# One wait in place of four ahead of the row gathers of a two-layer graph attention block

## The chip, the cores and the metric

One core of one Trainium2 chip. The metric is the device time of one execution in microseconds, the median of several runs. A single profiled execution gives the span, the busy times and the timelines.

## What is computed

A block of a graph transformer over 6250 nodes of 256 features and 106250 directed edges: two layers of graph attention, a linear attention over all nodes, and a mixture of six experts, two for each node. The change is in the stage of the edges, which runs once for each layer. Cut to that:

```python
xp = (x @ W).reshape(-1, Hh, C)
alpha = a_src[src] + a_dst[dst] + a_edge
alpha = jax.nn.leaky_relu(alpha, NEG_SLOPE)
m = jax.lax.stop_gradient(jax.ops.segment_max(alpha, dst, num_segments=n_nodes))
ex = jnp.exp(alpha - m[dst])
denom = jax.ops.segment_sum(ex, dst, num_segments=n_nodes)
alpha = ex / (denom[dst] + 1e-16)
msg = xp[src] * alpha[:, :, None]
out = jax.ops.segment_sum(msg, dst, num_segments=n_nodes)
```

The edges are sorted by their destination. Each edge needs the row of its source node, which can be any row.

## The kernel before, in words

Each engine runs a program of its own, written out by hand; semaphores are the only order between engines. A first stage writes a table of one row for each node to memory, 276 floats wide: the 256 projected features, the 8 source scores, and 24 half-width pieces of the destination scores. `edges` (line 591) then works through the edges in 52 groups (`NG`) of 16 tiles (`GT`), a tile being 128 edges; this stage runs twice, for layer 0 and layer 1, with a joining stage between them.

The table's rows of a group's edges come in through sixteen gathers of GpSimd, one for each tile (`gather`, lines 702 to 710): an indirect DMA that fetches 128 rows by 128 indices. They land in `rows[q]`, of which there are two, `q` being the group's number modulo two. So the rows of group g + 2 go to the places of group g, and the place of tile k is free once message k of group g is made. That is what line 707 waits for, gather by gather. `msg` is raised by 32 ahead of all (line 899), so the first two groups pass without waiting; from then on gather k of group g + 2 waits for message k of group g.

VectorE makes the messages (`message`, line 742): the rows of one tile times that tile's probabilities, one instruction, and one count on `msg`. Its step for group g (line 866) makes the messages 0 to 15 of group g, and between them does the softmax of group g + 1 and the one-hot matrices of groups g to g + 2. The places between the messages are set by the number k in the step. The ones that matter here: behind message 4 stands `leaky` of group g + 1 (line 758), which waits at line 760 for all sixteen gathers of group g + 1, copies the indices of group g + 3 (line 756) and adds up the scores (lines 767 to 772); behind messages 7, 8, 10, 11 and 12 stand the pieces of the softmax. Until `leaky` has its rows, VectorE makes no further message. In the trace the index copy `e_idx` of line 756 is thus the first instruction behind that wait, and the first, second and third `e_msg` behind it are messages 5, 6 and 7 of the step.

TensorE turns scores and probabilities (`turn_alpha`, `turn_prob`), adds the messages up by one-hot matrices (`totals`, line 1087, `e_ps_sum`), and makes the destination scores of group g + 2 (`scores`, line 1055). ScalarE takes the sums away. SyncE loads, for each group, `relb` (line 674, the edges' distances spread over all partitions, 512 KB), `eattr` (line 676) and `mark` (line 681); a load of `relb` waits for TensorE's scores that were the last to use its place (line 673).

Of the kernel before, what the change touches and what calls it, by code (L numbers as in the profile page):

```python
# [590 lines left out]
def edges(nc, sb, pb, sem, v):  # L591
# [15 lines left out]
    with ExitStack() as ctx:  # L607
        def tmp(name, shape, dt=F32):
            return sb(f"e{layer}_{name}", shape, dt, ctx)
# [38 lines left out]
        msg = tmp("msg", [P, RM, F])  # L648
# [15 lines left out]
        s = {n: sem(f"e{layer}_{n}", ctx) for n in names}  # L664
# [4 lines left out]
        @block.sync  # L669
        def _(sp):  # L670
            def fetch(g, q, i):

                sp.wait_ge(s["scores"], g + 1)
                sp.dma_start(relb[:, q], v["rel_rows"][bass.ds(g * GT, GT), :].unsqueeze(0).broadcast_to((P, GT, P))
                             ).then_inc(s[f"rel{q}"], 16)
                sp.dma_start(eattr[:, q], v["edge_b"][:, bass.ds(g * 2, 2), :]).then_inc(s[f"eattr{q}"], 16)

            def fetch_marks(g, q):
                if not isinstance(g, int) or g >= 2:
                    sp.wait_ge(s["prob"], g - 1)  # L680
                sp.dma_start(mark[:, q], marks[bass.ds(g, 1)].rearrange("a k h e -> (a k h) e").rearrange("p (m e) -> p m e", m=2)
                             ).then_inc(s[f"mark{q}"], 16)

            def step(g, q, i):
                fetch(g, q, i)
                if not isinstance(g, int) or g >= 1:
                    fetch_marks(g - 1, 1 - q)

            for g in range(4):
                step(g, g % 2, g // 2)  # L690
                if g == 0:
                    sp.dma_start(dst_score[:], table[0:NP, F + H:TW].rearrange("(b p) f -> p b f", p=P)).then_inc(s["pieces"], 16)
            for i in range(2, NG // 2):
                for q in range(2):
                    step(2 * i + q, q, i)
            fetch_marks(NG - 1, 1)

        @block.gpsimd
        def _(pool):
            pool.sem_inc(s_on, 1)  # L700

            def gather(g, q):

                pool.wait_ge(s["idx"], g + 1)
                for k in range(GT):

                    pool.wait_ge(s["msg"], 16 * g + k + 1)
                    nc.gpsimd.indirect_dma_start(  # L708
                        out=rows[q][:, k, :], out_offset=None, in_=table[0:NP],
                        in_offset=bass.IndirectOffsetOnAxis(ap=idx[:, q, k:k + 1], axis=0)).then_inc(s[f"rows{q}"], 16)  # L710

            for i in range(0, NG // 2):
                for q in range(2):
                    gather(2 * i + q, q)
# [1746 lines left out]
```

## Time and profile before

| | |
|---|---|
| median of 3 runs | 2994.5 us (2994.15 to 2996.55) |
| the profiled execution | 2992.84 us, span 2991.0 us |
| busy in the span | PE 2385.3, DVE 2136.6, POOL 2023.6, ACT 1130.2 us |
| gathers of line 708 | 1664, busy 1587.7 us, first at 119.6, last at 2385.4 us |
| granted TensorE clock, mean | 0.837 |

PE is TensorE, DVE VectorE, POOL GpSimd, ACT ScalarE and SP SyncE. A group of rows gives busy time, the mean duration of one instruction, and the idle time of its engine just before, with what ended most of it; "issue" is idle time for which the profile shows nothing that was waited for. A timeline row gives start and duration in microseconds, engine, line, what is written and read, the count of merged instructions, and in brackets the idle time before it where there is any. A gather's row is the time in which GpSimd issues it; its data moves afterwards. `SPq` is SyncE's queue; its rows are the issue of a load.

### The profile page before, as it was taken

How to read it: one execution, taken by the hardware profiler on the slowest of the kernel's cores; microseconds unless marked ns; L12 is line 12 of the kernel's file. 1: busy time of each engine (PE TensorE's matmuls, PEld its weight loads, DVE VectorE, ACT ScalarE, POOL GpSimd, SP SyncE). 2: the span in 40 equal slices, each digit the busy share in tenths (PEclk: the TensorE clock that was granted, in tenths of full speed). 3: DMA queues.
4: the chain of work that ended last, by engine and by line, in shares of the span. 5: the costliest groups of instructions: out<-in, count | busy, mean ns of one | idle time of the engine just before them, and what ended most of it. 6: DMA issues, size and time to landing. Idle time of an engine off the chain costs nothing. (4 is left out here: it accounts for less than half of the span.)

```text
span 2991.0 us, 57920 instructions
## 1 busy us (share of the span) xinstructions
PE 2385.3 (80%) x15613; PEld 2034.8 (68%) x15614; DVE 2136.6 (71%) x6378; ACT 1130.2 (38%) x3915; POOL 2023.6 (68%) x2269
## 2 busy tenths in 40 slices
PE   6588888888988888857788778778777768499897
PEld 4466776777767776636677667677676646388786
DVE  7377877787777777617777778778777777666565
ACT  3234444444444444522333333333333346322222
POOL 4577777777777776367777777777777647166665
PEclk9678878898778888967877888788888869699999
DMA  8855656555656555145565655565556525445443
GB/s 254 213 154 166 172 153 170 168 164 167 171 154 174 160 170 139 48 139 163 172 178 166 175 171 172 168 180 168 173 164 176 142 83 197 128 151 163 125 121 90
DMA packets 282384, 475.56 MB, mean 159 GB/s; under 512 B 69125, under 2 KB 191645, under 8 KB 282117
## 3 DMA queue, kind: packets, MB, share of 16 engines
q0 software_dynamic: 96912, 288.68, 35.0%
q1 hardware_dynamic: 120884, 137.12, 15.0%
q10 hardware_dynamic: 64320, 46.56, 5.0%
q8 instruction: 124, 2.03, 0.3%
q14 instruction: 144, 1.17, 0.1%
HBM read 398.47 MB, written 75.78 MB: 159 GB/s over the span
## 5 line engine op out<-in xcount | busy, mean ns | idle before, releaser
L708 POOL DMA_INDIRECT e_rows<-table,e_idx x1664 | 1587.7, 954 | 562.1 <-issue 420.0
L1094 PE MATMUL e_ps_sum<-e_hot,e_msg 128*128 128x128 f32 x6656 | 1119.2, 327 | 78.0 <-DVE e_msg L749 77.0
L1094 PEld LDWEIGHTS e_ps_sum<-e_hot,e_msg 128*128 128x128 f32 x6656 | 996.3, 232 | 132.6 <-DVE e_msg L749 120.9
L946 ACT ACTIVATE acc<-e_ps_sum 128x256 f32 x1664 | 639.4, 384 | 688.6 <-PE e_ps_sum L1094 563.5
L749 DVE TENSOR_TENSOR e_msg<-e_rows,e_ps_pr 128x256 f32<-128x256 f32 x1664 | 667.5, 412 | 23.7 <-issue 1.0
L1074 PEld LDWEIGHTS e_ps_al<-e_dst_score,e_hotT 128*128 128x128 bf16 x3328 | 241.6, 100 | 152.9 <-issue 78.1
L1074 PE MATMUL e_ps_al<-e_dst_score,e_hotT 128*128 x3328 | 313.5, 181 | 33.6 <-DVE e_hotT L738 27.8
L756 DVE COPY e_idx<-src_sb 128x16 int32<-128x16 int32 x106 | 19.5, 186 | 404.8 <-DMA e_rows<-table,e_idx 404.7
L724 DVE TENSOR_TENSOR e_hot<-e_ps_pr,rel 128x508 f32<-128x508 f32 x416 | 282.4, 679 | 0.0
L938 ACT ACTIVATE e_ps_pr<-e_less 128x128 f32<-128x128 f32 x104 | 29.2, 281 | 657.1 <-DVE e_less L785 657.1
L1081 PE MATMUL e_ps_al<-ident,e_lr 128*128 128x128 f32 x104 | 39.6, 381 | 286.0 <-DVE e_lr L772 283.3
L1081 PEld LDWEIGHTS e_ps_al<-ident,e_lr 128*128 128x128 f32 x104 | 16.1, 155 | 305.0 <-DVE e_lr L772 304.7
L2292 ACT ACTIVATE x_h<-x,eb 128x128 f32<-128x128 f32 x216 | 67.7, 364 | 269.7 <-PE x L2366 269.7
L738 DVE TENSOR_SCALAR e_hotT<-e_relb,pcolf 128x512 bf16<-128x512 bf16 x416 | 148.8, 358 | 26.7 <-PE e_ps_al L1074 22.5
L738 DVE TENSOR_SCALAR e_hotT<-e_relb,pfar 128x512 bf16<-128x512 bf16 x416 | 152.6, 367 | 0.0
L947 ACT ACTIVATE parts<-e_ps_sum 128x8 f32<-128x8 f32 x832 | 142.5, 171 | 0.0
L2387 PE MATMUL x<-acc,x_h 128*128 x432 | 121.8, 405 | 19.1 <-DVE x_h L2322 12.5
L2333 DVE TENSOR_TENSOR x_raw<-x,eb3b 128x256 f32<-128x256 f32 x108 | 45.9, 425 | 115.1 <-PE x L2387 113.4
L2366 PEld LDWEIGHTS x<-x_h,x_w 128*128 128x128 f32 x864 | 109.3, 195 | 27.2 <-ACT x_h L2292 16.7
L2366 PE MATMUL x<-x_h,x_w 128*128 128x128 f32 x864 | 124.0, 287 | 2.3 <-ACT x_h L2292 1.0
L2366 PE MATMUL x<-x_yT,x_w 128*128 128x128 f32 x864 | 116.5, 279 | 0.0
L1106 PE MATMUL e_ps_a<-wkq,e_xT 128*128 128x512 f32 x200 | 111.6, 687 | 0.0
(370 smaller groups left out, 3569.2 us busy)
## 6 DMA issues: line engine op xcount, KB each, us to landing
e_relb<-rel_rows SPq DMA_DIRECT2D x104, 512.0 KB, 4.4
e_rows<-table,e_idx POOLq DMA_INDIRECT x1664
e_eattr<-in_edge_b SPq DMA_DIRECT2D x104, 128.0 KB, 5.1
e_xT<-turned_x ACTq DMA_DIRECT2D x100, 128.0 KB, 3.0
e_xr<-in_x ACTq DMA_DIRECT2D x100, 128.0 KB, 3.2
node<-l_row SPq DMA_DIRECT2D x25, 512.0 KB, 3.1
table<-t_row SPq DMA_DIRECT2D x25, 276.0 KB, 4.2
table<-j_row SPq DMA_DIRECT2D x25, 276.0 KB, 2.4
```

The source lines that it names most:

```text
L708: nc.gpsimd.indirect_dma_start(out=rows[q][:, k, :], out_offset=None, in_=table[0:NP], in_offset=bass.IndirectOffsetOnAxis(ap=idx[:, q, k: ...
L724: nc.vector.tensor_tensor(hot[:, slot, :, 0:P - 1], iota[c][:, 0:P - 1].unsqueeze(1).broadcast_to((P, 4, P - 1)), rel[:, bass.ds(g * GT + ...
L738: op = nc.vector.tensor_scalar(hotT[:, r % 2, far], relb[:, q, 4 * r:4 * r + 4, :], number[:, 0:1], None, ALU.is_equal)
L749: nc.vector.tensor_tensor(msg[:, (16 * g + k) % RM, :].rearrange("p (h c) -> p h c", c=C), rows[q][:, k, 0:F].rearrange("p (h c) -> p h c" ...
L946: nc.scalar.activation(acc[:, :, bass.ds(at[k + e], P)], ps_sum[pair % 3][:, e], ACT.Copy).then_inc(s["window"], 1)
L947: nc.scalar.activation(parts[:, bass.ds(g * GT + k, 2)].rearrange("p t a b -> p (t a) b"), ps_sum[pair % 3][:].rearrange("p t a n -> p (t ...
L1074: op = nc.tensor.matmul(parts_al[:, m, :], hotT[:, r % 2, far, k, :], pieces[:, bass.ds(b + far, 1), :].rearrange("p a c -> p (a c)"), sta ...
L1094: op = nc.tensor.matmul(ps_sum[pair % 3][:, e, a], msg[:, (16 * g + k + e) % RM, a * P:a * P + P], hot[:, (4 * g + k // 4) % RH, (k + e) % ...
L1106: op = nc.tensor.matmul(ps_a[:], xT[:, q, a, :], wkq[:, a, :], start=(a == 0), stop=(a == 1))
L2292: op = nc.scalar.activation(h1[:, a, :], ps_1[q][:, a * P:a * P + P], ACT.Relu, bias=eb[:, 0, bass.ds(e, 1), a:a + 1].rearrange("p e a -> ...
L2366: op = nc.tensor.matmul(ps[k % 2][:, a * P:a * P + P], w[:, k % 2, m, h, a * P:a * P + P], of[:, h, :], start=(h == 0), stop=(h == 1))
L2387: op = nc.tensor.matmul(ps_3[k % 2][:, 0:F], h2[:, h, :], ew[:, 2, bass.ds(e, 1), h, :].rearrange("p e f -> p (e f)"), start=(h == 0), sto ...
```

## The change

GpSimd waits ahead of gathers 0, 4, 8 and 12 of a group alone, and there for the last of the four messages that free the places of the next four gathers: gather 0 waits for message 3 of the group two before, gather 4 for message 7, gather 8 for message 11, gather 12 for message 15. Gathers 1 to 3, 5 to 7, 9 to 11 and 13 to 15 follow without a wait. All else is the same.

```diff
                 pool.wait_ge(s["idx"], g + 1)
                 for k in range(GT):
 
-                    pool.wait_ge(s["msg"], 16 * g + k + 1)
+                    if k % 4 == 0:
+                        pool.wait_ge(s["msg"], 16 * g + k + 4)
                     nc.gpsimd.indirect_dma_start(
                         out=rows[q][:, k, :], out_offset=None, in_=table[0:NP],
                         in_offset=bass.IndirectOffsetOnAxis(ap=idx[:, q, k:k + 1], axis=0)).then_inc(s[f"rows{q}"], 16)
```

## Rows read from the trace of the kernel before

**Rows 1.** The costliest groups; the columns are: busy us, mean ns of one, idle before

```profile
L708 POOL DMA_INDIRECT e_rows<-table,e_idx x1664 | 1587.7, 954 | 562.1 <-issue 420.0
...
L756 DVE COPY e_idx<-src_sb 128x16 int32<-128x16 int32 x106 | 19.5, 186 | 404.8 <-DMA e_rows<-table,e_idx 404.7
```

**Rows 2.** Line 708, what ended GpSimd's idle time before it (us, times)

```profile
  DVE e_msg L749: 131.4, 413
```

**Rows 3.** Timeline of GpSimd, layer 0 (start, duration, engine, line, names, idle before)

```profile
612.86 0.96 POOL L708 DMA_INDIRECT e_rows<-table,e_idx  x1 [0.30 <-DVE e_msg L749]
...
619.14 0.94 POOL L708 DMA_INDIRECT e_rows<-table,e_idx  x1 [0.30 <-issue]
...
632.95 0.95 POOL L708 DMA_INDIRECT e_rows<-table,e_idx  x1 [0.30 <-issue]
```

**Rows 4.** Timeline of VectorE, the same stretch

```profile
613.17 0.42 DVE L749 TENSOR_TENSOR e_msg<-e_rows,e_ps_pr 128x256 f32<-128x256 f32 x1
...
615.84 0.17 DVE L756 COPY e_idx<-src_sb 128x16 int32<-128x16 int32 x1 [2.25 <-DMA e_rows<-table,e_idx]
...
619.67 0.41 DVE L749 TENSOR_TENSOR e_msg<-e_rows,e_ps_pr 128x256 f32<-128x256 f32 x1
...
628.63 0.42 DVE L749 TENSOR_TENSOR e_msg<-e_rows,e_ps_pr 128x256 f32<-128x256 f32 x1
...
637.90 0.17 DVE L756 COPY e_idx<-src_sb 128x16 int32<-128x16 int32 x1 [5.49 <-DMA e_rows<-table,e_idx]
```

**Rows 5.** Timeline of VectorE, first and last line 767 of each layer

```profile
143.17 0.28 DVE L767 TENSOR_TENSOR e_al<-e_ps_al,e_rows 128x128 f32<-128x128 f32 x1
...
1193.53 0.29 DVE L767 TENSOR_TENSOR e_al<-e_ps_al,e_rows 128x128 f32<-128x128 f32 x1 [4.17 <-DMA e_rows<-table,e_idx]
...
1341.20 0.28 DVE L767 TENSOR_TENSOR e_al<-e_ps_al,e_rows 128x128 f32<-128x128 f32 x1
...
2389.40 0.29 DVE L767 TENSOR_TENSOR e_al<-e_ps_al,e_rows 128x128 f32<-128x128 f32 x1 [4.77 <-DMA e_rows<-table,e_idx]
```

**Rows 6.** Timeline of GpSimd, the indirect DMAs of line 1558

```profile
2418.36 0.95 POOL L1558 DMA_INDIRECT fix<-base,fix_rows  x1 [0.30 <-issue]
2419.61 0.94 POOL L1558 DMA_INDIRECT fix<-base,fix_rows  x1 [0.30 <-issue]
```

**Rows 7.** Timeline of VectorE, a step of layer 1

```profile
1811.83 0.17 DVE L756 COPY e_idx<-src_sb 128x16 int32<-128x16 int32 x1 [1.74 <-DMA e_rows<-table,e_idx]
...
1815.97 0.41 DVE L749 TENSOR_TENSOR e_msg<-e_rows,e_ps_pr 128x256 f32<-128x256 f32 x1
...
1824.40 0.42 DVE L749 TENSOR_TENSOR e_msg<-e_rows,e_ps_pr 128x256 f32<-128x256 f32 x1
```

**Rows 8.** Timeline of GpSimd, a gather that waited for a message

```profile
186.47 0.94 POOL L708 DMA_INDIRECT e_rows<-table,e_idx  x1 [0.61 <-DVE e_msg L749]
```

**Rows 9.** Timeline of VectorE, the message that it waited for

```profile
185.79 0.41 DVE L749 TENSOR_TENSOR e_msg<-e_rows,e_ps_pr 128x256 f32<-128x256 f32 x1
```

**Rows 10.** Timeline of GpSimd, the last gathers of three more groups

```profile
715.79 0.94 POOL L708 DMA_INDIRECT e_rows<-table,e_idx  x1 [0.30 <-issue]
...
860.77 0.94 POOL L708 DMA_INDIRECT e_rows<-table,e_idx  x1 [0.30 <-issue]
...
1809.04 0.95 POOL L708 DMA_INDIRECT e_rows<-table,e_idx  x1 [0.30 <-DVE e_msg L749]
```

**Rows 11.** Timeline of VectorE, the index copies behind the first two of these

```profile
720.35 0.17 DVE L756 COPY e_idx<-src_sb 128x16 int32<-128x16 int32 x1 [6.92 <-DMA e_rows<-table,e_idx]
...
866.16 0.17 DVE L756 COPY e_idx<-src_sb 128x16 int32<-128x16 int32 x1 [7.49 <-DMA e_rows<-table,e_idx]
```

**Rows 12.** Timeline of SyncE's queue, three loads of relb

```profile
614.28 0.32 SPq L674 DMA_DIRECT2D e_relb<-rel_rows  x1
...
633.05 0.32 SPq L674 DMA_DIRECT2D e_relb<-rel_rows  x1
...
713.98 0.32 SPq L674 DMA_DIRECT2D e_relb<-rel_rows  x1
```

## Prediction

> **What bounds the kernel now.** I read the costliest groups first, then who waits for GpSimd's gathers, then the timelines of GpSimd, VectorE and SyncE over the same steps. In the groups the gather of line 708 is the largest: 1664 instructions of 954 ns, and its engine is idle 562.1 us around them, of which 420.0 us stand under "issue" [rows 1]. 1664 gaps of 0.30 us are 499 us, so GpSimd issues one gather every 1.25 us almost without a break, and only some 63 us are anything else. The same view shows who pays: VectorE's index copy of line 756, which stands right behind the wait for a whole group of rows, is preceded by 404.7 us of idle time ended by the gathers' DMA, about 4.0 us in each of 102 steps. The waits for messages (line 749) that this change regroups are short today: 131.4 us over 413 gathers, 0.32 each, which is the plain gap [rows 2].
>
> The timelines give the loop. The gather at 612.86 is the 384th of layer 0, the last (k = 15) of its group; that at 619.14 is k = 4 of the next group and that at 632.95 its k = 15 [rows 3]. On VectorE message 4 ends at 613.59; then the engine waits 2.25 us, until the copy at 615.84; messages 5, 6 and 7 follow, message 7 ending at 620.08 and message 15 at 629.05; the next copy comes at 637.90 [rows 4]. So the rows of the last gather reach VectorE 2.98 us after its start in one step and 4.95 us in the next; I call this time the landing. From one last gather to the next is 20.09 us: sixteen gathers. VectorE is early in every step, GpSimd's rate sets the end. Per step, from the first to the last e_al of line 767, 51 steps of layer 0 take (1193.53 - 143.17) / 51 = 20.60 us, and of layer 1 (2389.40 - 1341.20) / 51 = 20.55 us [rows 5].
>
> **The change, part by part.** Three of four waits go, and the fourth asks for the last message of its block of four. Nothing is moved past a queue; the number of gathers, their bytes and the index copies stay.
>
> 1. *Waits taken away.* A gap of 0.30 us stands also between gathers that have no wait between them: line 1558 issues its indirect DMAs in a row without one, and they start 1.25 us apart with the same gap [rows 6]. So I take 0 as the gain. The bound on the other side is the whole gap, 0.30 us, for the twelve gathers of a group without a wait; it is a rival below.
>
> 2. *The wait that now bites.* GpSimd issues gathers 15, 0, 1, 2, 3, and then gather 4. Today gather 4 needs message 4, which is done before VectorE stops for the rows; at 619.14 it goes. Now it needs message 7, and message 7 stands behind that stop: it ends at 620.08, 4.24 us after the index copy (layer 1: 1815.97 + 0.41 - 1811.83 = 4.55) [rows 4, 7]. Behind the waiting gather 4 stand all the gathers of the group, the fifteenth among them, for which VectorE waits. So a loop closes: rows landed, message 7, gather 4, eleven more starts, landing, rows landed. A gather that waits starts 0.27 us after its message: the one at 186.47 behind the message that ends at 186.20 [rows 8, 9]. From gather 4 to gather 15 are 632.95 - 619.14 = 13.81 us [rows 3]. The step is then 4.24 + 0.27 + 13.81 = 18.32 us plus the landing in layer 0, and 18.63 plus the landing in layer 1. The cover that GpSimd has is 619.14 - 612.86 = 6.28 us of gathers against the landing + 4.51, so it stands still for the landing - 1.77 us, which is positive for each landing seen.
>
> 3. *The other three waits* of a group cost nothing: gather 0 needs message 3, done before the stop; gather 8 needs message 11; gather 12 needs message 15, which ends 13.21 us after the copy (layer 1: 12.99) [rows 4, 7], while GpSimd comes to gather 12 at 4.51 + 8 x 1.255 = 14.55. This cover of 1.1 us is thin: if it were gone, each 1 us of a later message 15 would add up to 1 us a step.
>
> 4. *The landing.* No row shows it in the new order of events, so it is bounded by the rows of today: 2.98 and 2.79 us at the short end (layers 0 and 1), 866.16 - 860.77 = 5.39 us at the long one [rows 3, 4, 7, 10, 11]. What separates them is SyncE's 512 KB load of relb. Issued 1.42 us after the last gather (614.28), it leaves a landing of 2.98; issued 0.10 us after it (633.05) 4.95; issued 1.81 us before it (713.98, gather at 715.79) 720.35 - 715.79 = 4.56 [rows 3, 4, 10, 11, 12]. That load comes 4.00 us after message 15 (633.05 - 629.05), as it waits for TensorE's scores behind it. In the new loop it is issued 13.21 + 4.00 = 17.2 us after the copy, and the last gather starts at 18.3: 1.1 us later, between the two long cases. I take 4.8 us; in layer 1, 17.0 against 18.6, 1.6 us later, 4.6 us.
>
> The Trainium skill (DMA: Bandwidth & Descriptors, section "Anatomy of one DMA — SWDGE (gpsimd) path") gives such a DMA about 2.0 us plus its bytes at 436 GB/s, which for 128 rows of 276 floats is an estimate of 2.3 us whatever else moves; with it the sum would be about 3013 us instead of mine. The trace speaks against it, with 2.79 us at the least and twice that beside the other load.
>
> **The sum.** Layer 0: 18.32 + 4.8 = 23.12 us a step, 2.52 more than 20.60, times 51 steps = +129 us. Layer 1: 18.63 + 4.6 = 23.23, 2.68 more, = +137 us. Prologue and the stages outside do not change. The profiled execution took 2992.84 us (span 2991.0), 1.66 us below the median of the runs; 2992.8 + 265 = **3258 us**, 9% slower.
>
> **Rivals.**
> - *The landing stays at the middle of today's* (2.98 + 4.95) / 2 = 3.97 us, because TensorE, idle longer in each step, gives its scores later and the load of relb slips behind the last gather. For: today's steps alternate between the two cases. Against: the lead of 1.1 us has to shrink to nothing and beyond. Steps of 22.29 and 22.60: +1.69 and +2.05, times 51 = +191, 3184 us.
> - *The landing is short throughout,* 2.98 and 2.79, if that load falls wholly outside it. Steps of 21.30 and 21.42: +0.70 and +0.87, +80, 3073 us. It needs the load to be issued some 1.4 us behind the last gather in every step. The figure of the Trainium skill above is this rival taken further.
> - *Faster: the wait is what the gap pays for.* Nine of the eleven starts from gather 4 to 15 lose a wait; if each lost 0.30 us, the last gather came at 18.32 - 2.70 = 15.62 after the copy, ahead of relb's load, with the short landing: 18.60 and 18.72 a step, -2.00 and -1.83, -195, 2797 us. It decides once a wait-free gather saves more than 2.52 / 9 = 0.28 us. Against it: the wait-free gathers of line 1558 with their gap of 0.30.
> - *No effect:* GpSimd is so far behind the messages that waiting for message 7 hides. 2994 us. Against: gather 4 starts 0.94 us ahead of the end of message 7 in the short case [rows 3, 4].
>
> **How the numbers follow.** A measurement of this kernel tells about 0.2%, 6 us, from no change. Chances: my forecast (landing 4.3 to 5.4 us, up to 3330) 0.62; landing of the middle 0.20; short 0.09; faster 0.03; no effect 0.02; still slower than the longest landing makes it (5.39 in all steps: 23.71 and 24.02, +336, 3329), with TensorE late for message 15, 0.04. The range takes in the first two: 3150 to 3330, leaving out 0.18. Faster 0.03, same 0.02, slower 0.95.
>
> **What would show it.** Right: the idle time before the index copy grows by some 265 us, from 404.7 to about 670; that before the gathers from 562 to about 825, now ended by e_msg, with one break of about 3 us in each group, ahead of k = 4, and 0.30 elsewhere; from copy to copy 23 us; gather 4 starts 0.27 us after message 7; relb's load stands about 1 us ahead of the last gather. The size is wrong if the landing is not near 4.7; the reasoning is wrong if GpSimd has no break ahead of k = 4, or gathers without a wait follow closer than 1.25 us.

## The result, and the profile after

The change makes the kernel slower: 3231.65 us (median of 8 runs, 3223.39 to 3240.56) against 2993.99 us (8 runs, 2987.43 to 2997.51) on the same chips, a ratio of 1.079, 95% interval 1.078 to 1.081. The forecast was 3258 us in a range of 3150 to 3330. The profiled execution spans 3227.0 us where that of before spans 2991.0.

The costliest groups of the changed kernel (busy us, mean ns of one, idle before; its lines stand one lower from line 708 on) answer to [rows 1]:

```profile
L709 POOL DMA_INDIRECT e_rows<-table,e_idx x1664 | 1575.5, 947 | 814.5 <-issue 472.9
...
L757 DVE COPY e_idx<-src_sb 128x16 int32<-128x16 int32 x106 | 20.7, 197 | 642.6 <-DMA e_rows<-table,e_idx 642.4
```

The gathers themselves take 1575.5 us, 12 less than before. GpSimd's idle time around them grew by 252 us (562.1 to 814.5) and VectorE's ahead of the index copy by 238 us (404.8 to 642.6): each of the two accounts for the whole loss of 238 us. The view of line 709 names what ended GpSimd's idle time; it answers to [rows 2]:

```profile
  issue: 472.9, 1385
  DVE e_msg L750: 330.8, 277
```

Messages ended 277 breaks instead of 413, and these cost 200 us more. The timelines show which. A step of layer 0, first GpSimd, then VectorE, then SyncE's queue (start, duration, engine, line, names, idle before), beside [rows 3, 4, 12]:

```profile
669.13 0.95 POOL L709 DMA_INDIRECT e_rows<-table,e_idx  x1 [0.30 <-issue]
...
674.13 0.95 POOL L709 DMA_INDIRECT e_rows<-table,e_idx  x1 [0.30 <-issue]
678.92 0.95 POOL L709 DMA_INDIRECT e_rows<-table,e_idx  x1 [3.85 <-DVE e_msg L750]
...
692.67 0.95 POOL L709 DMA_INDIRECT e_rows<-table,e_idx  x1 [0.30 <-issue]
```

```profile
674.41 0.17 DVE L757 COPY e_idx<-src_sb 128x16 int32<-128x16 int32 x1 [6.72 <-DMA e_rows<-table,e_idx]
...
678.24 0.41 DVE L750 TENSOR_TENSOR e_msg<-e_rows,e_ps_pr 128x256 f32<-128x256 f32 x1
...
697.79 0.17 DVE L757 COPY e_idx<-src_sb 128x16 int32<-128x16 int32 x1 [6.56 <-DMA e_rows<-table,e_idx]
```

```profile
668.33 0.32 SPq L674 DMA_DIRECT2D e_relb<-rel_rows  x1
...
691.82 0.32 SPq L674 DMA_DIRECT2D e_relb<-rel_rows  x1
```

The last gather of a group starts at 669.13, and gathers 0 to 3 of the next follow without a break. Then GpSimd stands still: gather 4 needs message 7, the rows land at 674.41, message 7 ends at 678.65, and gather 4 starts 0.27 us later, after a break of 3.85 us where 0.30 is the plain gap. From there the gathers run on to the last at 692.67, 13.75 us later, whose rows land 5.12 us after its start. Nowhere else in this group is there more than the plain gap. In 86 of the 100 groups from the third of each layer on, gather 4 has such a break, 247 us in all beyond the plain gap.

In the other 14, every seventh group, GpSimd stands still ahead of gather 1 instead, for 3.3 to 4.7 us, and by then message 7 is done when gather 4 comes. The kernel before has these breaks too, in the same groups and for 2.4 to 4.5 us; the trace names nothing that ended them, and what causes them is open. One of the kernel before, then one of the changed kernel:

```profile
843.24 0.94 POOL L708 DMA_INDIRECT e_rows<-table,e_idx  x1 [4.53 <-issue]
```

```profile
768.88 0.95 POOL L709 DMA_INDIRECT e_rows<-table,e_idx  x1 [4.53 <-issue]
```

The same step in layer 1, GpSimd's last gathers, VectorE's copies and SyncE's loads:

```profile
1985.90 0.94 POOL L709 DMA_INDIRECT e_rows<-table,e_idx  x1 [0.30 <-issue]
...
2008.44 0.95 POOL L709 DMA_INDIRECT e_rows<-table,e_idx  x1 [0.30 <-issue]
```

```profile
1989.86 0.17 DVE L757 COPY e_idx<-src_sb 128x16 int32<-128x16 int32 x1 [6.05 <-DMA e_rows<-table,e_idx]
...
2012.29 0.18 DVE L757 COPY e_idx<-src_sb 128x16 int32<-128x16 int32 x1 [5.95 <-DMA e_rows<-table,e_idx]
```

```profile
1984.52 0.32 SPq L674 DMA_DIRECT2D e_relb<-rel_rows  x1
...
2007.05 0.32 SPq L674 DMA_DIRECT2D e_relb<-rel_rows  x1
```

Here the landing is 3.96 and 3.85 us, with relb's load issued 1.38 and 1.39 us ahead of the last gather; in layer 0 it is 5.28 and 5.12, with the load 0.80 and 0.85 us ahead. Over the groups 2 to 50 of each layer the mean landing is 4.86 us in layer 0 and 4.04 in layer 1 (3.98 and 3.82 in the kernel before). The first and last line of the scores in each layer give the steps, as [rows 5] did:

```profile
143.27 0.28 DVE L768 TENSOR_TENSOR e_al<-e_ps_al,e_rows 128x128 f32<-128x128 f32 x1
...
1325.71 0.29 DVE L768 TENSOR_TENSOR e_al<-e_ps_al,e_rows 128x128 f32<-128x128 f32 x1 [6.04 <-DMA e_rows<-table,e_idx]
...
1470.86 0.28 DVE L768 TENSOR_TENSOR e_al<-e_ps_al,e_rows 128x128 f32<-128x128 f32 x1
...
2626.75 0.29 DVE L768 TENSOR_TENSOR e_al<-e_ps_al,e_rows 128x128 f32<-128x128 f32 x1 [6.67 <-DMA e_rows<-table,e_idx]
```

(1325.71 - 143.27) / 51 = 23.19 us in layer 0, 2.59 more than before, and (2626.75 - 1470.86) / 51 = 22.66 us in layer 1, 2.11 more. Times 51 that is 132 + 108 = 240 us.

### The profile page after: what moved, and what is told of

Same layout as the page of the kernel before. It is cut to its first block and busy times, and to the rows that moved or that the text cites. A ratio compares the mean times of both kernels' runs of the same rounds, so it can differ in the third digit from the quotient of the medians.

```text
span 3227.0 us, 57920 instructions
## 1 busy us (share of the span) xinstructions
PE 2411.6 (75%) x15613; PEld 2062.9 (64%) x15614; DVE 2134.3 (66%) x6378; ACT 1126.9 (35%) x3915; POOL 2012.2 (62%) x2269
## 5 line engine op out<-in xcount | busy, mean ns | idle before, releaser
L709 POOL DMA_INDIRECT e_rows<-table,e_idx x1664 | 1575.5, 947 | 814.5 <-issue 472.9
L1095 PEld LDWEIGHTS e_ps_sum<-e_hot,e_msg 128*128 128x128 f32 x6656 | 1009.2, 235 | 68.8 <-DVE e_msg L750 51.8
L1082 PE MATMUL e_ps_al<-ident,e_lr 128*128 128x128 f32 x104 | 47.7, 459 | 541.6 <-DVE e_lr L773 541.6
L757 DVE COPY e_idx<-src_sb 128x16 int32<-128x16 int32 x106 | 20.7, 197 | 642.6 <-DMA e_rows<-table,e_idx 642.4
L1082 PEld LDWEIGHTS e_ps_al<-ident,e_lr 128*128 128x128 f32 x104 | 18.3, 176 | 561.4 <-DVE e_lr L773 561.4
L1075 PEld LDWEIGHTS e_ps_al<-e_dst_score,e_hotT 128*128 128x128 bf16 x3328 | 232.8, 98 | 164.6 <-issue 89.8
```

The lines of the kernel that those rows point to most:

```text
L709: nc.gpsimd.indirect_dma_start(out=rows[q][:, k, :], out_offset=None, in_=table[0:NP], in_offset=bass.IndirectOffsetOnAxis(ap=idx[:, q, k: ...
L1075: op = nc.tensor.matmul(parts_al[:, m, :], hotT[:, r % 2, far, k, :], pieces[:, bass.ds(b + far, 1), :].rearrange("p a c -> p (a c)"), sta ...
L1095: op = nc.tensor.matmul(ps_sum[pair % 3][:, e, a], msg[:, (16 * g + k + e) % RM, a * P:a * P + P], hot[:, (4 * g + k // 4) % RH, (k + e) % ...
```

## Experiments

The theory: gather 4's wait for message 7 closes a loop (rows landed, message 7, gather 4, eleven more starts, landing), and relb's load sets how long the landing is. Rivals: every block costs its share; bursts of gathers cost by themselves; a wait costs or saves something on GpSimd.

**Gather 4's wait alone.** All gathers wait singly, but gather 4 asks for message 7.

```diff
-                    pool.wait_ge(s["msg"], 16 * g + k + 1)
+                    pool.wait_ge(s["msg"], 16 * g + (8 if k == 4 else k + 1))
```

> Every gather waits for its own place as before, only gather 4 of a group waits for message 7. One wait decides: the whole loss is here, 3232 us within 0.5%, a break of about 2.5 us ahead of gather 4 in each group and 0.30 us elsewhere. Rival, each block of four costs its share: a quarter of 238 us, 3053. Rival, the loss is that gathers come in bursts without waits: 2994.

One execution, 3244.69 us, 0.4% above the changed kernel. Two of its breaks ahead of gather 4 (GpSimd's timeline):

```profile
665.59 0.94 POOL L708 DMA_INDIRECT e_rows<-table,e_idx  x1 [3.82 <-DVE e_msg L749]
...
688.89 0.94 POOL L708 DMA_INDIRECT e_rows<-table,e_idx  x1 [3.60 <-DVE e_msg L749]
```

The breaks are longer than the 2.5 us expected: 86 of them in the run, 3.2 us on the mean. A single later wait does the whole of it, with fifteen of sixteen waits as before. Neither bursts nor shares of blocks are needed.

**All blocks but gather 4's.** Gathers 4 to 7 wait singly, the other three blocks as in the change.

```diff
-                    if k % 4 == 0:
+                    if 4 <= k < 8:
+                        pool.wait_ge(s["msg"], 16 * g + k + 1)
+                    elif k % 4 == 0:
```

> Blocks of four as in the change, but gathers 4 to 7 wait singly. One wait decides: 2994 us within 0.5%, no break ahead of gather 4. Rival, each block costs its share: three quarters of 238 us, 3172.

One execution, 3148.13 us: neither. My theory as I had put it fell here. GpSimd's timeline shows breaks ahead of gathers 8 (661.68) and 12 (667.09):

```profile
661.68 0.95 POOL L711 DMA_INDIRECT e_rows<-table,e_idx  x1 [2.11 <-DVE e_msg L752]
...
667.09 1.07 POOL L711 DMA_INDIRECT e_rows<-table,e_idx  x1 [0.71 <-DVE e_msg L752]
```

That the two waits stand clear in the changed kernel is true only because gather 4 has already been held there. The new reading: each wait for a message behind the stop closes a loop of its own, and the longest one counts. Two runs put it to the test, each with a single late wait.

```diff
-                    pool.wait_ge(s["msg"], 16 * g + k + 1)
+                    pool.wait_ge(s["msg"], 16 * g + (12 if k == 8 else k + 1))
```

> Single waits as before, only gather 8 of a group waits for message 11. If each late wait closes a loop of its own: 8.03 + 0.27 + 8.77 = 17.07 us plus the landing (17.35 in layer 1), and with relb's load issued 0.2 us behind the last gather a landing of 4.9: steps of 22.0 and 22.1, 3146 us, as much as the run with all but gather 4's block had (3148). Rival, that loss is the sum of the blocks 8 and 12: half of it, 3072.

```diff
-                    pool.wait_ge(s["msg"], 16 * g + k + 1)
+                    pool.wait_ge(s["msg"], 16 * g + (16 if k == 12 else k + 1))
```

> Single waits as before, only gather 12 of a group waits for message 15. Loop of its own: 13.38 + 0.27 + 3.76 = 17.4 us plus the landing (17.2 in layer 1), with relb's load issued together with the last gather, a landing of 4.9: steps of 22.3 and 21.9, 3150 us. Rival, the sum of the blocks: 3072. Rival, the wait of gather 12 is short enough to hide: 2998.

One execution each: 3128.79 and 3141.07 us. GpSimd's timelines, gather 8 in the first and gather 12 in the second run, layer 1:

```profile
1914.34 0.94 POOL L708 DMA_INDIRECT e_rows<-table,e_idx  x1 [2.11 <-DVE e_msg L749]
```

```profile
1911.82 1.07 POOL L708 DMA_INDIRECT e_rows<-table,e_idx  x1 [1.86 <-DVE e_msg L749]
```

Each alone costs about what both together cost, some 130 to 150 us; the sum over blocks (3072) is out. The three loops are 18.3, 17.1 and 17.4 us plus the landing in layer 0, so the one through gather 4 covers the other two.

**relb's load held back.** SyncE waits, ahead of the load for group g, until the scores of group g - 2 are added up, which is just behind the landing. The loads of `eattr` (128 KB) and `mark` (64.5 KB) stand behind relb's in the same queue, so they are held back with it.

```diff
                 sp.wait_ge(s["scores"], g + 1)
+                if g >= 2:
+                    sp.wait_ge(s["leaky"], g - 1)
```

First on the changed kernel:

> The changed kernel, with SyncE's load of relb held back until VectorE has the rows of the group and has added up its scores (leaky). If that load is what makes the landing long: landing 2.9 and 2.8 us in the layers instead of 4.9 and 4.05, steps of 18.28 + 2.9 = 21.2 and 18.59 + 2.8 = 21.4, and 3232 - 51 x (2.0 + 1.25) = 3065 us. Rival, the gathers behind the break make the landing long themselves: 3232.

One execution, 3077.00 us against 3065. GpSimd's last gather and gather 4 of the next group, VectorE's copy, SyncE's load:

```profile
1033.19 0.95 POOL L711 DMA_INDIRECT e_rows<-table,e_idx  x1 [0.30 <-issue]
...
1040.54 0.94 POOL L711 DMA_INDIRECT e_rows<-table,e_idx  x1 [1.39 <-DVE e_msg L752]
```

```profile
1036.02 0.17 DVE L759 COPY e_idx<-src_sb 128x16 int32<-128x16 int32 x1 [5.18 <-DMA e_rows<-table,e_idx]
```

```profile
1037.56 0.32 SPq L676 DMA_DIRECT2D e_relb<-rel_rows  x1
1037.92 0.43 SPq L678 DMA_DIRECT2D e_eattr<-in_edge_b  x1
1038.40 0.43 SPq L683 DMA_DIRECT2D e_mark<-marks  x1
```

The loads now come behind the copy, the landing is 2.83 us, and the break ahead of gather 4 falls from 3.85 to 1.39. So SyncE's loads are what made the landing long; relb's is the largest of the three, but its share alone is not shown. A microsecond of landing is nearly a microsecond of step once the loop is closed: in layer 0 the mean landing falls by 1.99 us (4.86 to 2.87) and the step by 1.89 (23.19 to 21.29), in layer 1 by 1.19 (4.04 to 2.85) and 1.12 (22.66 to 21.54). The 155 us that came back are 1.5 us in each of 102 steps.

Then on the kernel before:

> The kernel before, with the same load held back in the same way. If GpSimd's rate alone bounds the kernel before, the shorter landing buys nothing: 2994 us within 0.3%, the idle time ahead of the index copy still near 405 us, only the landing falls from 3.9 to about 2.9. Rival, the landing is part of the loop already: 1 us less in each of 102 steps, about 2890.

2974.34 us, ratio 0.992 (interval 0.990 to 0.995): a small gain, neither nothing nor 100 us. Its groups:

```profile
L710 POOL DMA_INDIRECT e_rows<-table,e_idx x1664 | 1583.9, 952 | 548.5 <-issue 399.4
...
L758 DVE COPY e_idx<-src_sb 128x16 int32<-128x16 int32 x106 | 19.4, 185 | 390.4 <-DMA e_rows<-table,e_idx 390.2
```

GpSimd's idle time is 548.5 us against 562.1 [rows 1], and the span 2975.7 against 2991.0. GpSimd's rate bounds the kernel before in most steps. Two of its breaks shrink. After the longest landings even single waits had bitten now and then, ahead of gathers 5 and 6, as at 186.47 with 0.61 us [rows 8]: 5.6 us in all beyond the plain gap, and 0.3 now. And the breaks ahead of gather 1 in every seventh group fall from 39.7 to 31.2 us beyond it; why the loads lengthen them is open.

**The stop moved.** The change with its blocks of four, but `leaky` behind message 7 (`highest` and TensorE's `turn_alpha` move along).

```diff
-                    if softmax and k == 4:
+                    if softmax and k == 7:
                         leaky(n, p, i if p == 1 else i + 1, more=ahead)
-                    if softmax and k == 7:
+                    if softmax and k == 8:
                         highest(n, p, i if p == 1 else i + 1)
...
-                    if softmax and k == 4:
+                    if softmax and k == 7:
                         turn_alpha(n)
```

> The changed kernel with its blocks of four, but VectorE's stop for the rows (leaky) stands behind message 7 instead of message 4, and TensorE's turn of the scores moves with it. Message 7 then is done before the stop. If the place of the stop is what makes the wait bite: 2994 us within 0.7%, no break ahead of gather 4, and ahead of gather 8 (message 11) one only where the landing is over some 5.4 us. Rival, waiting for four places at once costs by itself: 3232.

3018.82 us, ratio 1.008 (1.006 to 1.011), a little above the band: 213 of the 238 us are gone though the blocks are all there. What is left is 21 us over the kernel before on the same chip. I put it down to gather 8 after the longest landings, which is a part of it: the trace has 10.8 us beyond the plain gap ahead of gather 8, 6.5 ahead of gather 12, and 62 instead of 40 ahead of gather 1 in every seventh group. With both edits together it should go too:

> The changed kernel with its blocks of four, VectorE's stop behind message 7, and the load of relb held back until the scores are added up. With a landing of 2.9 us no wait of the four should bite (gather 8 has 11.3 us of gathers as cover against the landing + 5.9): steps of 20.4, 2975 us within 0.5%, as the kernel before has with the load held back alone. Rival, the blocks still cost what they cost with the stop moved and the load in its place, 21 us: 2996.

2965.40 us, ratio 0.992 (0.990 to 0.994): 0.8% faster than the kernel before, with four waits a group. Outside the breaks ahead of gather 1 in every seventh group (31.5 us), no gather from the third group of a layer on has more than the plain gap ahead of it.

```profile
L711 POOL DMA_INDIRECT e_rows<-table,e_idx x1664 | 1580.4, 950 | 548.3 <-issue 502.8
...
L759 DVE COPY e_idx<-src_sb 128x16 int32<-128x16 int32 x106 | 19.0, 181 | 299.6 <-DMA e_rows<-table,e_idx 299.4
```

**Sixteen waits again.** The same two edits with the single waits of the kernel before:

> The stop behind message 7 and the load held back, as in the run before (2965 us), but with a wait ahead of each gather again. If a wait that is already met costs GpSimd nothing: 2965 us within 0.4%, gaps of 0.30 us. Rival, twelve waits more in a group cost something: at 0.05 us each 12 x 104 x 0.05 = +62, 3027.

2971.63 us, ratio 0.990 (0.988 to 0.991). The two differ by 0.2%, on different chips, and the ratios to the kernel before on the same chip stand the other way round with intervals that overlap: twelve waits more in a group cost nothing that can be told.

**Blocks of two and of eight.**

```diff
-                    if k % 4 == 0:
-                        pool.wait_ge(s["msg"], 16 * g + k + 4)
+                    if k % 2 == 0:
+                        pool.wait_ge(s["msg"], 16 * g + k + 2)
```

> Blocks of two: gather 4 waits for message 5, 1.8 us behind the stop. The loop is then 1.79 + 0.27 + 13.77 + landing = 15.8 us plus the landing, under GpSimd's 20.1 as long as the landing is under 4.2: 2994 to 3015 us. Rival, the loss goes with the number of waits taken out (8 of 16 against 12): 238 x 8 / 12 = +159, 3153.

3014.34 us, ratio 1.007 (1.005 to 1.009), inside the band: message 5 is the first behind the stop, and GpSimd has nearly enough gathers to cover it.

```diff
-                    if k % 4 == 0:
-                        pool.wait_ge(s["msg"], 16 * g + k + 4)
+                    if k % 8 == 0:
+                        pool.wait_ge(s["msg"], 16 * g + k + 8)
```

> Blocks of eight: gather 0 waits for message 7, so fifteen starts lie between that message and the last gather: 4.51 + 18.78 = 23.3 us plus the landing. The load of relb is then issued some 6 us ahead of the last gather, so the landing should be short, 2.9 and 2.8: steps of 26.2 and 26.4, 3573 us; with the landings of the changed kernel 3740. Rival, the loss goes with the number of waits taken out (14 against 12): 3272.

One execution, 3638.14 us. GpSimd's last gather of a group and gather 0 of the next, VectorE's copy and message 7, SyncE's load:

```profile
724.25 0.94 POOL L709 DMA_INDIRECT e_rows<-table,e_idx  x1 [0.30 <-issue]
732.07 0.94 POOL L709 DMA_INDIRECT e_rows<-table,e_idx  x1 [6.87 <-DVE e_msg L750]
```

```profile
727.07 0.18 DVE L757 COPY e_idx<-src_sb 128x16 int32<-128x16 int32 x1 [9.90 <-DMA e_rows<-table,e_idx]
...
730.90 0.41 DVE L750 TENSOR_TENSOR e_msg<-e_rows,e_ps_pr 128x256 f32<-128x256 f32 x1
```

```profile
717.73 0.32 SPq L674 DMA_DIRECT2D e_relb<-rel_rows  x1
```

The load is issued 6.5 us ahead of the last gather and the landing is 2.82 us, as expected of it; the loop is longer by fifteen starts. The 65 us above my figure are 0.64 a step, of which 0.49 stand here: gather 0 starts 0.76 us after message 7 ends (731.31), not 0.27. The loss over the kernel before is 17, 238 and 641 us for blocks of two, four and eight: it follows the distance from the stop to the message waited for and the starts behind it, not the 8, 12 and 14 waits saved.

## Why the prediction was right

- *The bound.* GpSimd's rate, with VectorE waiting in every step: right for most steps. Of the 63 us that the prediction set aside as anything else, 40 are the breaks ahead of gather 1 in every seventh group, which it did not see; its sign of one break ahead of k = 4 in each group came true in 86 of 100. Holding SyncE's loads back gave 0.8%, so the landing had a small part in the step already.
- *Waits taken away are worth nothing.* Right: the gaps of the gathers without a wait are 0.30 us (674.13, 692.67), and the pair of runs with four and with sixteen waits differs by 0.2%. The faster rival is out.
- *The wait that bites.* Right in place and size: from the copy to message 7 4.24 us (678.65 - 674.41), gather 4 0.27 us later, 13.75 us to the last gather; forecast 4.24, 0.27 and 13.81. Its run alone gives the loss.
- *The other three waits cost nothing.* True in the changed kernel, where gather 4 has held GpSimd already, as the prediction's 14.55 us for gather 12 assumed. It did not see that each of these waits closes a loop too: the waits of gathers 8 and 12 alone cost 130 to 150 us. The loop through gather 4 is longer and covers them.
- *The landing.* The term that was off, in layer 1. In layer 0 I took 4.8 us, and the mean is 4.86 (a step of 23.19 us against the forecast 23.12). In layer 1 I took 4.6, and the mean is 4.04; the step was 22.66 instead of 23.23, 0.57 x 51 = 29 us less, a little more than the 26 us between 3258 and the measured time. The reason for the interpolation, that relb's load moves ahead of the last gather and lengthens the landing, held. But both rows that it runs between, 4.95 and 4.56, are of layer 0 [rows 3, 4, 10, 11, 12], and layer 1 of the kernel before had rows of its own. In one the load is issued 2.05 us ahead of the last gather, and the landing is 3.72 (SyncE's queue, GpSimd, VectorE):

```profile
1478.28 0.32 SPq L674 DMA_DIRECT2D e_relb<-rel_rows  x1
...
1480.33 0.94 POOL L708 DMA_INDIRECT e_rows<-table,e_idx  x1 [0.30 <-issue]
...
1484.05 0.24 DVE L756 COPY e_idx<-src_sb 128x16 int32<-128x16 int32 x1 [6.42 <-DMA e_rows<-table,e_idx]
```

  Four more steps of that layer with the load 2.0 to 2.1 us ahead have 3.72 to 3.93 us, one with it 1.81 ahead has 4.60, one with it 1.11 ahead 5.20. So the rows left the landing of layer 1 open between some 3.7 and 5.2 us, and it came out at the low end; why it is shorter there than in layer 0 is not shown.

  That layer 0 comes out within 0.1 us is partly luck: its single landings in the changed kernel run from 2.87 to 5.98 us, and in the kernel before from 2.81 to 6.02 (gather at 508.92, copy at 514.94), so 5.39 was not the long end. The place of relb's load does not fix the landing alone: in layer 0 of the kernel before, steps with it 1.9 to 2.0 us behind the last gather have landings from 3.4 to 5.5 us.
- *Rivals of the landing.* Short throughout (3073) did not come; holding the loads back makes it true, and gives 3077. In the middle of today's throughout (3184) did not come as a time either, but in layer 1 the mean of 4.04 us is that rival's 3.97. Its reason was another: it has the load slip behind the last gather, and the load stands ahead of it in 48 of the 49 steps, by 1.5 us on the mean.

## What to carry to other kernels

Waiting once for several places saves nothing where the instruction's own issue, not its wait, fills the engine; what it does is to move the wait to the last of the several. Before grouping waits, look for what the waiting engine's partner does between the first and the last signal: where it stops there for the very work that stands behind the wait, the grouping closes a loop, and the price is the longest such loop less the engine's own rate. And a transfer that the loop does not wait for can still be in it: held back until the rows had landed, relb's load, with the two behind it, gave 155 us in the changed kernel and some 20 in the one before.

## What I had not expected of the hardware

The same gather lands 2.8 us after its start when relb's 512 KB load, with the two that follow it, is issued well before it (6.5 us) or behind its landing, and 5.1 us on the mean (4.65 to 5.98) in the 32 steps of layer 0 where that load is issued 0.6 to 0.9 us ahead. In the run with blocks of eight gather 0 starts 0.76 us after its message in the step shown, where gather 4 needs 0.27; it is the one gather that also waits for the index copy, but whether that is the cause wasn't tried.
